# A fused attention and channel-mix kernel: its input transposes replaced by normalising with tokens in columns, and a q-k projection moved by one step

## The chip, the cores and the metric

The kernel runs on one core of one Trainium2 chip. The metric is device time in microseconds (us) of one launch: 510.67 us, the median of three runs (510.35 to 511.33).

## The reference

The input x is 16 batches of 256 tokens of 128 features, all fp32. The output is x + attention(xn) + mix(xn), where xn is the layer norm of x over its features.

```python
xn = (x - mean(x)) / sqrt(var(x) + 1e-5)
# attention: 16 heads of 64, causal
qkv = einsum('bse,ehd->bshd', xn, qkv_w) + qkv_b
q, k, v = split(qkv, 3)
probs = softmax(where(tril, q @ k^T / 8, very_negative))
attn = einsum('bqhd,hde->bqe', probs @ v, out_w) + out_b
# channel mix: xp is xn shifted by one token, zero in front
xr = mu_r * xn + (1 - mu_r) * xp ; xk = mu_k * xn + (1 - mu_k) * xp
mix = sigmoid(xr @ W_r^T) * (relu(xk @ W_k^T)**2 @ W_v^T)
```

## The kernel before, in words

**Steps.** A batch is four steps (t = 0 to 3), each of four heads, that is two pairs of heads. `Fori` runs the batches 1 to 14; batch 0, four steps ahead of it and the last batch are written out. Each engine has a program of its own, and semaphores tie them together; the order of the work on an engine is the order in which its `step_work` calls the helpers, written out by hand. Two batches overlap: step s makes the scores of its own four heads (`score_pair`, L513), turns the probabilities of the step before (`turn_head`, L527, twelve fp32 transposes on TensorE), and on odd steps multiplies the probabilities of two earlier steps with the values (`pv_work`, L589).

**Side jobs.** The table JOBS gives each step four more jobs for TensorE (`side_work`, L457): q-k projections of a pair of heads ("qk", six products of 256 columns, each operand split into a high and a low fp32r part), blocks of values ("v", three products of 512 columns), the channel mix ("mix_rk", six products; "mix_v", three) and the transposes of the next batch's normalised input ("xT", two fp32 transposes, L472). They write the two PSUM banks `ps_side0` and `ps_side1`; BANKS says which. A job waits until the job before it in its bank has been copied out (L464 to L466): q-k jobs by ScalarE's two `activation` calls (L681), values by L687, mix_rk by L696 and L697.

```python
JOBS = ((("qk", 2), ("qk", 3), ("v", 0), ("v", 1)),
        (("qk", 4), ("qk", 5), ("qk", 6), ("mix_rk",)),
        (("qk", 7), ("v", 2), ("v", 3), ("xT",)),
        (("qk", 0), ("qk", 1), None, ("mix_v",)))
BANKS = ((1, 0, 1, 0), (0, 1, 0, 1), (0, 1, 0, 1), (0, 1, None, 0))
```

**A step on each engine.** TensorE, step 0 or 2: scores, job 0, job 1, output projection of two steps (twelve products into `ps_out`), job 2, transposes of four heads, job 3. Step 1 or 3: scores, probabilities times values into `ps_attn` and then into `ps_side1`, job 0, transposes, jobs 1 to 3. In an odd step job 1 writes `ps_side1` again, and `follows_values` (L463) makes it wait for `attnT_split`: VectorE must have taken the low part (`attn_lo`, L827) out of that bank. VectorE in an odd step (`step_with_values`): mask and maximum of four heads (`top_head`, L798), `split_x` (L877), low part of `ps_attn`, reciprocal and normalisation of head 0 (L808, L815), reciprocal of head 1, low part of `ps_side1`, three copies of turned probabilities (`copy_head`, L824), reciprocal of head 2, late work, `statistics` (two `bn_stats` at L853, two `bn_aggr` at L859) and normalisation of head 2. ScalarE does the exponentials (L705), the high parts (L720), the copies out of the side jobs and one head's copy (L715). GpSimd normalises heads 1 and 3 (L381) and does small work of the channel mix.

**The input's path.** For the next batch, SyncE loads x with tokens in rows into `x_in` (L334) once `xn` has been made of the old one. Step 1: VectorE's statistics; GpSimd adds eps (`var_eps`, L389) and takes the power -0.5 (`rstd`, L392). Step 2: VectorE makes `xn` (L886), TensorE transposes it into `ps_side1` at the end of the step (L472), ScalarE copies it to `xnT` (L692) and, as fp32r, to `xnT_hi` (L693). Step 3: VectorE makes `xnT_lo` (L877). The residual x is loaded once more with tokens in columns (`x_res`, L342).

Of the kernel before, what the change touches and what calls it, by code (L numbers as in the profile page):

```python
# [39 lines left out]
JOBS = ((("qk", 2), ("qk", 3), ("v", 0), ("v", 1)),  # L40
        (("qk", 4), ("qk", 5), ("qk", 6), ("mix_rk",)),
        (("qk", 7), ("v", 2), ("v", 3), ("xT",)),
        (("qk", 0), ("qk", 1), None, ("mix_v",)))

BANKS = ((1, 0, 1, 0), (0, 1, 0, 1), (0, 1, 0, 1), (0, 1, None, 0))
VALUES_BANK = 1
AHEAD = {(2, "xT"), (3, "qk")}
KINDS = ("mix_rk", "mix_v", "qk", "v", "xT")

# [107 lines left out]

def build(nc, x, xT, qkv_w, qkv_b, out_w, out_b, w_r, w_k, w_v, mu_r, mu_k, outT):
    with ExitStack() as ctx:
        def sb(name, shape, dt=F32):  # L160
# [25 lines left out]
        x_in = sb("x_in", [P, QB, E])  # L186
        stats = sb("stats", [P, QB, 6])
        mean_var = sb("mean_var", [P, QB, 2])
        var_eps = sb("var_eps", [P, QB])
        rstd = sb("rstd", [P, QB])  # L190
        xn = sb("xn", [P, QB, E])
        xnT = sb("xnT", [E, 1 + TOKENS])
        xnT_hi, xnT_lo = sb("xnT_hi", [E, TOKENS], F32R), sb("xnT_lo", [E, TOKENS], F32R)
# [53 lines left out]
        var_done = sem("var_done")  # L247
        rstd_done = sem("rstd_done")
        xn_done = sem("xn_done")
        xnT_done = sem("xnT_done")  # L250
# [35 lines left out]

        side_free = {"xT": xnT_hi_done, "qk": qk_ready, "v": v_ready, "mix_rk": relu_done, "mix_v": gated_done}

# [32 lines left out]
        def _(sync):  # L321
# [9 lines left out]
            def step_work(s):  # L331
                if s.t == 0 and s.batch(1):
                    wait(sync, xn_done, s.count(1, 1))
                    sync.dma_start(x_in[:], rows(s, 1)).then_inc(x_in_loaded, 16)  # L334
                if s.number() == START:
                    load_weights()
                if s.t == 2 and s.batch(-1):
                    wait(sync, y_done, s.count(1, 0))
                    sync.dma_start(outT[:, columns(s, -1)], y[:]).then_inc(y_free, 16)
                if s.t == 2 and s.batch():  # L340

                    sync.dma_start(x_res[:], xT[:, columns(s, 0)]).then_inc(x_res_loaded, 16)  # L342
# [5 lines left out]
        def _(pool):  # L348
# [36 lines left out]
            def step_work(s):  # L385
                norm_head(s.back(1), 3)
                if s.t == 1 and s.batch(1):
                    wait(pool, mean_done, s.count(1, 2))
                    pool.tensor_tensor(var_eps[:], mean_var[:, :, 1], eps[:], ALU.add).then_inc(var_done, 1)  # L389
                    wait(pool, var_done, s.count(1, 2))  # L390
                    wait(pool, xn_done, s.count(1, 1))
                    pool.tensor_tensor(rstd[:], var_eps[:], rsqrt_exp[:], ALU.pow).then_inc(rstd_done, 1)  # L392
                if s.t == 2 and s.batch():
                    wait(pool, relu_done, s.count(1, 1))
                    pool.tensor_tensor(k_act[:], k_relu[:], k_relu[:], ALU.mult).then_inc(k_act_done, 1)
                    if not s.first_batch():
                        pool.tensor_tensor(k_act_hi[:], k_relu[:], k_relu[:], ALU.mult).then_inc(k_act_hi_done, 1)
                if s.t == 3 and s.batch(1):
                    wait(pool, xnT_done, s.count(1, 2))
# [41 lines left out]
        def _(pe):  # L441
# [15 lines left out]
            def side_work(s, i):  # L457
# [5 lines left out]
                if s.follows_values(i):  # L463
                    wait(pe, attnT_split, s.waiting()[1].groups())  # L464
                elif last.has_job(n):
                    wait(pe, side_free[JOBS[last.t][n][0]], last.job(n))  # L466
                    if s.number() == -1 and JOBS[last.t][n][0] == "xT":
                        pe.wait_ge(xnT_done, 1)
                if kind == "xT":
                    wait(pe, xn_done, s.job(i))  # L470
                    for b in range(QB):
                        mm = pe.transpose(out[:, b * P:(b + 1) * P], xn[:, b, :], ident[:])  # L472
                elif kind == "qk":
                    if s.number() is not None and s.number() < STEPS:
# [29 lines left out]
                elif kind == "mix_v":  # L504
# [3 lines left out]
                    else:  # L508
                        wait(pe, k_act_split, s.count(1, 0))
                        mm = split_product(out[:, 0:TOKENS], [w[:] for w in mix_w[2]], (k_act_hi[:], k_act_lo[:]))  # L510
                mm.then_inc(side_done[kind], 1)

            def score_pair(s, j):  # L513
# [87 lines left out]
            def step_work(s):  # L601
# [11 lines left out]
                else:  # L613
# [10 lines left out]
                    side_work(s, 3)  # L624
                if s.number() == -2:
                    products_of_zeros(WARM_UP[1])

# [31 lines left out]
        def _(act):  # L659
# [11 lines left out]
            def side_work(s, i):  # L671
# [11 lines left out]
                elif kind == "v" and s.number() != 0:  # L683
# [3 lines left out]
                    act.copy(v[:, b, half * V_COLS:(half + 1) * V_COLS], out[:]).then_inc(v_ready, 1)  # L687
                elif kind == "xT":
                    if not s.first_input():
                        wait(act, mix_done, s.count(1, 1))  # L690
                        wait(act, xnT_split, s.count(1, 1))
                        act.copy(xnT[:, 1:], out[:, 0:TOKENS]).then_inc(xnT_done, 1)  # L692
                    act.copy(xnT_hi[:], out[:, 0:TOKENS]).then_inc(xnT_hi_done, 1)  # L693
                elif kind == "mix_rk":
# [27 lines left out]
            def plain_step(s):  # L722
# [14 lines left out]
                exp_head(s, 3)  # L737
                side_work(s, 3)

            def step_with_values(s):  # L740
# [42 lines left out]
        def _(dve):  # L783
# [65 lines left out]
            def statistics(s):  # L849
                if s.t == 1 and s.batch(1):  # L850
# [4 lines left out]
                    wait(dve, stats_done, s.count(1, 2))  # L855
                    wait(dve, xn_done, s.count(1, 1))
                    dve.memset(clear[:, GROUP:GROUP + 1], 0.0)
# [9 lines left out]
            def split_x(s):  # L867
                if s.t == 3 and s.batch(1):
                    wait(dve, xnT_hi_done, s.count(1, 2))
                    if s.first_input():  # L870

                        dve.tensor_tensor(xnT_lo[:], ps_side[BANKS[2][3]][:, 0:TOKENS], xnT_hi[:].bitcast(F32),
                                          ALU.subtract).then_inc(xnT_split, 1)
                        dve.wait_ge(mask_parts, 3)
                        dve.tensor_copy(xnT[:, 1:], ps_side[BANKS[2][3]][:, 0:TOKENS]).then_inc(xnT_done, 1)
                    else:
# [3 lines left out]
            def normalise(s):  # L880

                if s.t == (1 if s.first_input() else 2) and s.batch(1):
                    wait(dve, rstd_done, s.count(1, 2))
                    wait(dve, side_done["xT"], s.count(1, 1))
                    for b in range(QB):
                        last = dve.tensor_scalar(xn[:, b, :], x_in[:, b, :], mean_var[:, b, 0:1], rstd[:, b:b + 1],  # L886
                                                 ALU.subtract, ALU.mult)
                    last.then_inc(xn_done, 1)
# [37 lines left out]
            def step_with_values(s):  # L926
# [5 lines left out]
                top_head(s, 3)  # L932
                split_x(s)
                split_attn(first, ps_attn)
                invert_head(s, 0)
# [7 lines left out]
                late_work(s)  # L943
                statistics(s)
                norm_head(s, 2)
# [68 lines left out]
```

## Time and profile before

| | |
|---|---|
| median of three runs | 510.67 us |
| the profiled execution | 510.56 us, of which the span from the first to the last instruction is 508.8 us |
| busy: TensorE matmuls, weight loads | 499.2 us (98%), 434.2 us (85%) |
| busy: VectorE, ScalarE, GpSimd | 446.0 us (88%), 436.6 us (86%), 224.2 us (44%) |
| traffic | 8.78 MB, 17 GB/s |

PE is TensorE's matmuls, PEld its weight loads, DVE VectorE, ACT ScalarE, POOL GpSimd, SP SyncE. Matmuls overlap in the record, so 98% busy does not say that the array does useful work for 98% of the time; the distance between the starts of two matmuls says what one costs. Where a row has "[0.22 <-ACT qk L681]", the engine sat idle for that long before it and was released by that instruction. A row "x2" merges neighbouring instructions.

### The profile page before, as it was taken

The numbers are of one execution on the slowest core, as the hardware profiler recorded it, in microseconds if no ns is written. First come the engines' busy times: TensorE is split into PE (matmuls) and PEld (weight loads), VectorE is DVE, ScalarE is ACT, GpSimd is POOL, SyncE is SP. The second block draws the span as 40 slices with busy tenths as digits, with TensorE's granted clock in tenths as the row PEclk, the third lists the DMA queues.
The fourth block names the chain that finished last, engine by engine and source line by source line (L and its number), as shares of the span: only waits on it lengthen the run. The fifth ranks groups of instructions, "written<-read, shape, count | busy, mean of one in ns | idle before, by whom it ended". The sixth has DMA issues, their size and how long they took to land.

```text
span 508.8 us, 16163 instructions
## 1 busy us (share of the span) xinstructions
PE 499.2 (98%) x4377; PEld 434.2 (85%) x4377; DVE 446.0 (88%) x2266; ACT 436.6 (86%) x1542; POOL 224.2 (44%) x420
## 2 busy tenths in 40 slices
PE   8999999999999999999999999999999999999997
PEld 8878888888888888888888888888888888888886
DVE  5899898998989899898998989989898998989976
ACT  5898898888898888998988988888988889988884
POOL 5764544435442444434345434354424444343431
DMA  6000000101001010010100001010010100100000
GB/s 212 3 12 2 22 12 0 31 0 31 0 0 31 0 31 0 0 31 0 31 0 21 10 0 31 0 31 0 0 31 0 31 0 0 31 0 21 2 23 12
DMA packets 11599, 8.78 MB, mean 17 GB/s; under 512 B 1472, under 2 KB 11072, under 8 KB 11584
## 3 DMA queue, kind: packets, MB, share of 16 engines
q1 hardware_dynamic: 11008, 8.59, 5.6%
q8 instruction: 7, 0.11, 0.1%
q10 hardware_dynamic: 576, 0.01, 0.1%
q14 instruction: 8, 0.07, 0.1%
HBM read 6.50 MB, written 2.10 MB: 17 GB/s over the span
## 4 chain that ended last, share of the span: by engine, by line
PE 86%; ACT 8%; issue 3%; DVE 2%; POOL 0%; ACTq 0%; DVEq 0%; POOLq 0%
PE ps_side L453 28%; PE ps_head L523 18%; PE ps_head L537 12%; PE ps_out L453 9%; PE ps_attn L577 9%; PE ps_side L577 8%; ACT probs L705 4%; ACT qk L681 3%; ACT probsT L715 1%; PE ps_attn L444 1%; PE ps_side L472 1%; DVE probsT L824 1%; DVE probs L815 0%; ACT attnT_hi L720 0%; DVE scores L798 0%
## 5 line engine op out<-in xcount | busy, mean ns | idle before, releaser
L705 ACT ACTIVATE probs<-scores,neg_top 128x128 f32<-128x128 f32 (+1 forms) x512 | 228.8, 451 | 55.2 <-DVE neg_top L798 55.2
L381 POOL TENSOR_TENSOR probs<-probs,inv_total 128x128 f32<-128x128 f32 (+1 forms) x256 | 124.7, 508 | 201.1 <-DVE inv_total L808 200.9
L798 DVE CUSTOM_DVE_ANT_0 scores<-ps_head,mask 128x128 f32<-128x128 f32 (+1 forms) x512 | 152.8, 353 | 23.9 <-issue 23.9
L824 DVE COPY probsT<-ps_head 128x384 f32<-128x384 f32 x191 | 97.6, 553 | 20.9 <-PE ps_head L537 17.5
L681 ACT ACTIVATE qk<-ps_side,bias 128x256 f32<-128x256 f32 x256 | 106.0, 466 | 5.6 <-PE ps_side L453 4.9
L523 PE MATMUL ps_head<-qk 64*128 64x256 f32 (+1 forms) x1024 | 103.4, 339 | 1.3 <-ACT probsT L715 1.0
L523 PEld LDWEIGHTS ps_head<-qk 64*128 64x128 f32 x1024 | 84.9, 186 | 21.1 <-DVE probsT L824 5.1
L705 ACT ACTIVATION_READ_ACCUMULATOR probs<-scores,neg_top 128x1 f32 x512 | 99.0, 193 | 0.0
L537 PE MATMUL ps_head<-ident,probs 128*128 128x128 f32 x768 | 94.4, 273 | 0.0
L537 PEld LDWEIGHTS ps_head<-ident,probs 128*128 128x128 f32 x768 | 86.6, 141 | 4.4 <-issue 0.2
L815 DVE TENSOR_SCALAR probs<-probs,inv_total 128x128 f32<-128x128 f32 (+1 forms) x256 | 86.4, 380 | 2.9
L577 PE MATMUL ps_attn<-probsT,v 128*64 128x256 f32 (+1 forms) x512 | 48.7, 332 | 0.1
L577 PE MATMUL ps_side<-probsT,v 128*64 128x256 f32 x504 | 46.4, 326 | 0.0
L453 PE MATMUL ps_side<-xnT_hi,wq_hi 128*128 128x256 f32 x128 | 44.7, 349 | 0.6 <-ACT qk L681 0.5
L577 PEld LDWEIGHTS ps_attn<-probsT,v 128*64 128x64 f32 x512 | 31.7, 136 | 13.3 <-DVE probsT L824 0.3
L798 DVE DVE_READ_ACCUMULATOR2_ANT neg_top<- 128x1 f32 x512 | 42.1, 82 | 0.0
L577 PEld LDWEIGHTS ps_side<-probsT,v 128*64 128x64 f32 x504 | 33.0, 137 | 9.2 <-issue 0.2
L808 DVE RECIPROCAL inv_total<-total 128x2 f32<-128x2 f32 x256 | 40.1, 157 | 0.0
L453 PE MATMUL ps_out<-attnT_hi,wo_hi 128*128 128x256 f32 x128 | 36.3, 283 | 0.0
L453 PE MATMUL ps_out<-attnT_hi,wo_lo 128*128 128x256 f32 x128 | 36.1, 282 | 0.0
L453 PE MATMUL ps_side<-xnT_hi,wq_lo 128*128 128x256 f32 x128 | 36.1, 282 | 0.0
L453 PE MATMUL ps_out<-attnT_lo,wo_hi 128*128 128x256 f32 x128 | 36.1, 282 | 0.0
(115 smaller groups left out, 937.6 us busy)
## 6 DMA issues: line engine op xcount, KB each, us to landing
x_in<-x SPq DMA_DIRECT2D x16, 128.0 KB, 2.2
x_res<-xT SPq DMA_DIRECT2D x16, 128.0 KB, 2.3
outT<-y SPq DMA_DIRECT2D x16, 128.0 KB, 1.8
wqkv<-qkv_w SPq DMA_DIRECT2D x4, 384.0 KB, 5.9
wo<-out_w SPq DMA_DIRECT2D x1, 512.0 KB, 8.5
mix_wr<-w_r SPq DMA_DIRECT2D x1, 64.0 KB, 7.3
mix_wk<-w_k SPq DMA_DIRECT2D x1, 64.0 KB, 7.0
mix_wv<-w_v SPq DMA_DIRECT2D x1, 64.0 KB, 7.5
```

The costliest lines, as they stand in the source:

```text
L381: last = pool.tensor_tensor(block_probs, block_probs, inv_total[:, k, b:b + 1].to_broadcast([P, width]), ALU.mult)
L444: pe.matmul(ps_attn[:, 0:P], y[:, 0:P], y[:, P:TOKENS], start=True, stop=True)
L453: mm = pe.matmul(out, weights[a], acts[b], start=first and n == 0, stop=last and n == len(parts) - 1)
L523: mm = pe.matmul(ps_head[2 * j + n][:, cols], qk[at, pair, b * P:(b + 1) * P], qk[at, pair, TOKENS:TOKENS + (b + 1) * P], start=True, stop ...
L537: mm = pe.transpose(ps_head[k][:, cols], probs[:, u.t % 2, k, cols], ident[:])
L577: mm = pe.matmul(out[at, queries], v[:, b, h * D:(h + 1) * D], probsT[:, u.t, 2 * j + n, cols], start=(b == 0), stop=(b == QB - 1))
L681: last = act.activation(qk[:, p, cols], out[:, cols], ACT.Identity, bias=bias[:, n, p:p + 1])
L705: last = act.activation(probs[:, s.t % 2, k, cols], scores[:, k, cols], ACT.Exp, bias=neg_top[:, k, b:b + 1], scale=-1.0, accum_out=total[ ...
L798: last = dve.tensor_tensor_reduce(scores[:, k, cols], ps_head[k][:, cols], mask[:, cols], -D ** -0.5, HIGHEST, ALU.add, ALU.min, neg_top[: ...
L808: dve.reciprocal(inv_total[:, k, :], total[:, k, :]).then_inc(inv_done, 1)
L815: last = dve.tensor_scalar(block_probs, block_probs, inv_total[:, k, b:b + 1], None, ALU.mult)
L824: dve.tensor_copy(probsT[:, u.t, k, :], ps_head[k][:, 0:CAUSAL]).then_inc(probsT_dve, 1)
```

## The change

The input's transposes go for all batches but the first. x is now loaded a second time with tokens in columns (`x_next`). The means and the inverse deviations of the 256 tokens (`mean_var`, two numbers a token, the power written over the variance) go to a DRAM tensor and come back broadcast to all 128 partitions (`moments_all`). GpSimd subtracts the mean and multiplies by the inverse deviation over 128 x 256 elements, in step 2. ScalarE makes `xnT_hi` from the result at the end of step 2. VectorE's `statistics` moves ahead of the first `attn_lo` in odd steps, and its `xn` goes. The q-k job of pair 6 moves from step 1 to step 2, and the banks change with it. The diff, less the declarations of tensors and semaphores:

```diff
@@ -38,14 +38,14 @@
...
 JOBS = ((("qk", 2), ("qk", 3), ("v", 0), ("v", 1)),
-        (("qk", 4), ("qk", 5), ("qk", 6), ("mix_rk",)),
-        (("qk", 7), ("v", 2), ("v", 3), ("xT",)),
+        (("qk", 4), ("qk", 5), None, ("mix_rk",)),
+        (("qk", 6), ("qk", 7), ("v", 2), ("v", 3)),
         (("qk", 0), ("qk", 1), None, ("mix_v",)))
 
-BANKS = ((1, 0, 1, 0), (0, 1, 0, 1), (0, 1, 0, 1), (0, 1, None, 0))
+BANKS = ((1, 0, 1, 0), (0, 1, None, 0), (1, 0, 1, 0), (0, 1, None, 0))
 VALUES_BANK = 1
-AHEAD = {(2, "xT"), (3, "qk")}
-KINDS = ("mix_rk", "mix_v", "qk", "v", "xT")
+AHEAD = {(3, "qk")}
+KINDS = ("mix_rk", "mix_v", "qk", "v")
 
@@ tensors @@
+        x_next = sb("x_next", [E, TOKENS])
+        moments_all = sb("moments_all", [E, P, QB, 2])
+        centred = sb("centred", [E, TOKENS])
+        mean_all, rstd_all = (moments_all[:, :, :, n].rearrange("e p b -> e b p") for n in range(2))
@@ -284,7 +296,7 @@
...
 
-        side_free = {"xT": xnT_hi_done, "qk": qk_ready, "v": v_ready, "mix_rk": relu_done, "mix_v": gated_done}
+        side_free = {"qk": qk_ready, "v": v_ready, "mix_rk": relu_done, "mix_v": gated_done}
 
@@ -330,8 +342,19 @@
...
                 if s.t == 0 and s.batch(1):
-                    wait(sync, xn_done, s.count(1, 1))
+                    if s.number() == 0:
+                        sync.wait_ge(xn_done, 1)
+                    wait(sync, stats_done, s.count(1, 1))
                     sync.dma_start(x_in[:], rows(s, 1)).then_inc(x_in_loaded, 16)
+                    if not s.first_input():
+                        wait(sync, centred_done, s.count(1, 0))
+                        sync.dma_start(x_next[:], xT[:, columns(s, 1)]).then_inc(x_next_loaded, 16)
+                if s.t == 1 and s.batch(1) and not s.first_input():
+                    wait(sync, rstd_done, s.count(1, 2))
+                    sync.dma_start(moments, mean_var[:]).then_inc(moments_out, 16)
+                    wait(sync, moments_out, s.count(16, 16))
+                    wait(sync, xnT_done, s.count(1, 1))
+                    sync.dma_start(moments_all[:], moments.partition_broadcast(P)).then_inc(moments_in, 16)
                 if s.number() == START:
@@ -388,13 +411,25 @@
...
                     wait(pool, var_done, s.count(1, 2))
-                    wait(pool, xn_done, s.count(1, 1))
-                    pool.tensor_tensor(rstd[:], var_eps[:], rsqrt_exp[:], ALU.pow).then_inc(rstd_done, 1)
+                    pool.tensor_tensor(mean_var[:, :, 1], var_eps[:], rsqrt_exp[:], ALU.pow).then_inc(rstd_done, 1)
                 if s.t == 2 and s.batch():
...
                         pool.tensor_tensor(k_act_hi[:], k_relu[:], k_relu[:], ALU.mult).then_inc(k_act_hi_done, 1)
+                if s.t == 2 and s.batch(1) and not s.first_input():
+                    wait(pool, x_next_loaded, s.count(16, 16))
+                    wait(pool, moments_in, s.count(16, 16))
+                    pool.tensor_tensor(centred[:].rearrange("e (b p) -> e b p", b=QB),
+                                       x_next[:].rearrange("e (b p) -> e b p", b=QB), mean_all,
+                                       ALU.subtract).then_inc(centred_done, 1)
+                    wait(pool, centred_done, s.count(1, 1))
+                    wait(pool, mix_done, s.count(1, 1))
+                    wait(pool, xnT_split, s.count(1, 1))
+                    pool.tensor_tensor(xnT[:, 1:].rearrange("e (b p) -> e b p", b=QB),
+                                       centred[:].rearrange("e (b p) -> e b p", b=QB), rstd_all,
+                                       ALU.mult).then_inc(xnT_done, 1)
                 if s.t == 3 and s.batch(1):
@@ -464,13 +499,10 @@
...
                     wait(pe, side_free[JOBS[last.t][n][0]], last.job(n))
-                    if s.number() == -1 and JOBS[last.t][n][0] == "xT":
-                        pe.wait_ge(xnT_done, 1)
-                if kind == "xT":
-                    wait(pe, xn_done, s.job(i))
-                    for b in range(QB):
-                        mm = pe.transpose(out[:, b * P:(b + 1) * P], xn[:, b, :], ident[:])
-                elif kind == "qk":
+                elif s.number() == -1 and i == 1:
+                    pe.wait_ge(xnT_done, 1)
+                if kind == "qk":
                     if s.number() is not None and s.number() < STEPS:
@@ -509,6 +541,12 @@
...
                 mm.then_inc(side_done[kind], 1)
+            def first_xT():
+                pe.wait_ge(xn_done, 1)
+                for b in range(QB):
+                    mm = pe.transpose(ps_side[1][:, b * P:(b + 1) * P], xn[:, b, :], ident[:])
+                mm.then_inc(first_xT_done, 1)
 
@@ -623,6 +661,7 @@
...
                 if s.number() == -2:
+                    first_xT()
                     products_of_zeros(WARM_UP[1])
@@ -685,12 +724,6 @@
...
                     act.copy(v[:, b, half * V_COLS:(half + 1) * V_COLS], out[:]).then_inc(v_ready, 1)
-                elif kind == "xT":
-                    if not s.first_input():
-                        wait(act, mix_done, s.count(1, 1))
-                        wait(act, xnT_split, s.count(1, 1))
-                        act.copy(xnT[:, 1:], out[:, 0:TOKENS]).then_inc(xnT_done, 1)
-                    act.copy(xnT_hi[:], out[:, 0:TOKENS]).then_inc(xnT_hi_done, 1)
                 elif kind == "mix_rk":
@@ -736,6 +769,15 @@
...
                 side_work(s, 3)
+                if s.t == 2 and s.batch(1):
+                    if s.first_input():
+                        act.wait_ge(first_xT_done, 1)
+                        act.copy(xnT_hi[:], ps_side[1][:, 0:TOKENS]).then_inc(xnT_hi_done, 1)
+                    else:
+                        wait(act, side_done["v"], s.count(STEPS, STEPS))
+                        wait(act, xnT_done, s.count(1, 2))
+                        act.copy(xnT_hi[:], xnT[:, 1:]).then_inc(xnT_hi_done, 1)
 
@@ -853,7 +895,8 @@
...
                     wait(dve, stats_done, s.count(1, 2))
-                    wait(dve, xn_done, s.count(1, 1))
+                    if not s.first_input():
+                        wait(dve, moments_out, s.count(16, 0))
                     dve.memset(clear[:, GROUP:GROUP + 1], 0.0)
@@ -869,21 +912,19 @@
...
 
-                        dve.tensor_tensor(xnT_lo[:], ps_side[BANKS[2][3]][:, 0:TOKENS], xnT_hi[:].bitcast(F32),
+                        dve.tensor_tensor(xnT_lo[:], ps_side[1][:, 0:TOKENS], xnT_hi[:].bitcast(F32),
                                           ALU.subtract).then_inc(xnT_split, 1)
                         dve.wait_ge(mask_parts, 3)
-                        dve.tensor_copy(xnT[:, 1:], ps_side[BANKS[2][3]][:, 0:TOKENS]).then_inc(xnT_done, 1)
+                        dve.tensor_copy(xnT[:, 1:], ps_side[1][:, 0:TOKENS]).then_inc(xnT_done, 1)
                     else:
...
             def normalise(s):
-                if s.t == (1 if s.first_input() else 2) and s.batch(1):
+                if s.t == 1 and s.first_input():
                     wait(dve, rstd_done, s.count(1, 2))
-                    wait(dve, side_done["xT"], s.count(1, 1))
                     for b in range(QB):
-                        last = dve.tensor_scalar(xn[:, b, :], x_in[:, b, :], mean_var[:, b, 0:1], rstd[:, b:b + 1],
+                        last = dve.tensor_scalar(xn[:, b, :], x_in[:, b, :], mean_var[:, b, 0:1], mean_var[:, b, 1:2],
                                                  ALU.subtract, ALU.mult)
@@ -931,6 +972,7 @@
...
                 split_x(s)
+                statistics(s)
                 split_attn(first, ps_attn)
@@ -941,7 +983,6 @@
...
                 late_work(s)
-                statistics(s)
                 norm_head(s, 2)
```

## Rows read from the trace of the kernel before

**Rows 1.** The page: span and the busy time of TensorE.
```profile
span 508.8 us, 16163 instructions
PE 499.2 (98%) x4377; PEld 434.2 (85%) x4377; DVE 446.0 (88%) x2266; ACT 436.6 (86%) x1542; POOL 224.2 (44%) x420
```

**Rows 2.** Windows, steps 1, 2, 3, 0: length, busy PE, PEld, DVE, ACT, POOL; clock, DMA.
```profile
229.51:238.62 9.11, 8.89 (x85) 7.58 (x85) 8.45 (x42) 7.52 (x27) 3.11 (x6) 1.00 0.00 0
238.62:245.38 6.76, 6.76 (x55) 6.07 (x54) 4.95 (x29) 6.29 (x23) 4.78 (x10) 1.00 0.00 0
245.38:252.95 7.57, 7.57 (x76) 6.44 (x75) 7.52 (x38) 6.33 (x24) 2.52 (x5) 1.00 0.17 52
252.95:260.38 7.43, 7.43 (x60) 6.57 (x59) 6.64 (x34) 6.99 (x27) 2.91 (x5) 1.00 0.00 0
```

**Rows 3.** The waits: who waited for whom, microseconds in total, times, longest.
```profile
PEld ps_side L453 <- ACT qk L681: 7.7, 17, 0.7
```

**Rows 4.** Timeline of PE: start, length, and the idle time before it in brackets.
```profile
235.81 0.36 PE L453 MATMUL ps_side<-xnT_hi,wq_hi 128*128 128x256 f32 x1
...
237.71 0.39 PE L453 MATMUL ps_side<-x_mix_hi,mix_w_hi 128*128 128x256 f32 x1 [0.22 <-ACT qk L681]
237.94 0.28 PE L453 MATMUL ps_side<-x_mix_lo,mix_w_hi 128*128 128x256 f32 x1
...
240.13 0.38 PE L453 MATMUL ps_side<-xnT_hi,wq_hi 128*128 128x256 f32 x1
...
245.07 0.38 PE L472 MATMUL ps_side<-ident,xn 128*128 128x128 f32 x2
...
251.71 0.37 PE L453 MATMUL ps_side<-xnT_hi,wq_hi 128*128 128x256 f32 x1
...
252.50 0.28 PE L453 MATMUL ps_side<-k_act_hi,mix_w_hi 128*128 128x256 f32 x1
...
254.61 0.39 PE L453 MATMUL ps_side<-xnT_hi,wq_hi 128*128 128x256 f32 x1
```

**Rows 5.** Timeline of DVE in step 1.
```profile
229.72 1.53 DVE L815 TENSOR_SCALAR probs<-probs,inv_total 128x128 f32<-128x128 f32 x2
...
233.51 0.68 DVE L827 TENSOR_TENSOR attnT_lo<-ps_attn,attnT_hi 128x512 fp32r<-128x512 f32 x1
...
234.29 0.55 DVE L815 TENSOR_SCALAR probs<-probs,inv_total 128x128 f32<-128x128 f32 x2
...
234.83 0.68 DVE L827 TENSOR_TENSOR attnT_lo<-ps_side,attnT_hi 128x512 fp32r<-128x512 f32 x1
...
236.88 0.47 DVE L853 BATCH_NORM_STATS2 stats<-x_in 128x6 f32<-128x128 f32 x2
...
237.56 0.52 DVE L815 TENSOR_SCALAR probs<-probs,inv_total 128x128 f32<-128x128 f32 x2
```

**Rows 6.** Timeline of POOL in steps 1 and 2.
```profile
229.63 1.28 POOL L410 TENSOR_TENSOR x_mix_lo<-x_mix,x_mix_hi 128x512 fp32r<-128x512 f32 x1
...
237.72 0.20 POOL L389 TENSOR_TENSOR var_eps<-mean_var,eps 128x2 f32<-128x2 f32 x1 [4.78 <-DVE mean_var L859]
237.99 0.69 POOL L392 TENSOR_TENSOR rstd<-var_eps,rsqrt_exp 128x2 f32<-128x2 f32 x1
...
241.90 0.62 POOL L397 TENSOR_TENSOR k_act_hi<-k_relu 128x256 fp32r<-128x256 f32 x1
243.67 0.97 POOL L381 TENSOR_TENSOR probs<-probs,inv_total 128x128 f32<-128x128 f32 x2 [1.15 <-DVE inv_total L808]
```

**Rows 7.** DMA issues: operation, count, size, and median us to landing.
```profile
x_in<-x SPq DMA_DIRECT2D x16, 128.0 KB, 2.2
...
mu<-mu_k ACTq DMA_DIRECT2D x1, 0.5 KB, 4.4
```

**Rows 8.** Timeline of ACT in steps 1 and 3.
```profile
236.82 0.84 ACT L681 ACTIVATE qk<-ps_side,bias 128x256 f32<-128x256 f32 x2
...
246.13 0.38 ACT L693 CAST xnT_hi<-ps_side 128x256 fp32r<-128x256 f32 x1
247.48 0.40 ACT L705 ACTIVATE probs<-scores,neg_top 128x128 f32<-128x128 f32 x1 [0.96 <-DVE neg_top L798]
```

More of the change, by code:

```diff
@@ L158, in build @@
 def build(nc, x, xT, qkv_w, qkv_b, out_w, out_b, w_r, w_k, w_v, mu_r, mu_k, outT):
+    moments = nc.dram_tensor("moments", (P, QB, 2), F32).ap()
     with ExitStack() as ctx:
@@ L189, in build @@
         var_eps = sb("var_eps", [P, QB])
-        rstd = sb("rstd", [P, QB])
         xn = sb("xn", [P, QB, E])
+        x_next = sb("x_next", [E, TOKENS])
+        moments_all = sb("moments_all", [E, P, QB, 2])
+        centred = sb("centred", [E, TOKENS])
+        mean_all, rstd_all = (moments_all[:, :, :, n].rearrange("e p b -> e b p") for n in range(2))
         xnT = sb("xnT", [E, 1 + TOKENS])
@@ L248, in build @@
         rstd_done = sem("rstd_done")
+        moments_out = sem("moments_out")
+        moments_in = sem("moments_in")
+        x_next_loaded = sem("x_next_loaded")
+        centred_done = sem("centred_done")
+        first_xT_done = sem("first_xT_done")
         xn_done = sem("xn_done")
```

## The prediction

> **What bounds the kernel now.** I read the page first: the profiled execution took 510.56 us with a span of 508.8 us, so 1.8 us lie outside the span; it is 0.1 us under the median of the runs, and I take its time as the base. TensorE's matmuls are busy for 98% of the span [rows 1]. That is not yet a bound, since overlapping matmuls hide short stops. So I cut one batch in the middle into its four steps, each from TensorE's first score to the next step's, and took the window view [rows 2]. The granted clock is 1.00 in all four (the upper level, 2.4 GHz). The steps take 9.11, 6.76, 7.57 and 7.43 us, 30.87 us together, and in that time VectorE is busy for 27.6 us and ScalarE for 27.1 us. So TensorE sets the pace and the others have 3 to 4 us a batch to spare, but only on average: where a TensorE job waits for a bank, the engine that empties it is on the path. The view of waits shows such a place: q-k evacuation by ScalarE, 7.7 us of weight-load idleness in 17 waits [rows 3]. The timeline shows where: mix_rk of step 1 writes the bank that qk5 wrote, and starts at 237.71 when ScalarE's copy (236.82 + 0.84 = 237.66) is done [rows 4, 8]. I measure every change below by TensorE's starts in this batch and then multiply.
>
> **TensorE's work in step 1.** Up to qk5 at 235.81 nothing changes. From there to the next scores at 238.62 it takes 2.81 us now: qk5, qk6, the stop, mix_rk. Afterwards it is qk5 and mix_rk, and mix_rk writes bank 0, which was emptied of qk4 before the transposes, so the stop goes. A q-k job behind transposes costs 0.79 us (251.71 to 252.50), mix_rk 0.80 us: it takes 238.62 - 237.71 = 0.91 us now, of which 0.23 us lie between the first two products (237.71, 237.94) because of the restart, where products that follow one another cost some (0.91 - 0.23 - 0.09) / 5 = 0.12 us [rows 4]; the 0.09 us are an estimate, from step 3, whose three products take 0.45 us to the next scores (252.50 to 252.95), 3 x 0.12 and 0.09. So 1.60 us in place of 2.81: **-1.21 us** in step 1, before any new wait.
>
> **TensorE's work in step 2.** Its list becomes that of step 0 (q-k, q-k, output, values, transposes, values). Step 0 takes 7.43 us, of which its scores take 254.61 - 252.95 = 1.66 us, against 240.13 - 238.62 = 1.51 us in step 2: the second pair of step 0 waits for a q-k copy that step 2 does not have so late, since mix_rk lies between. So 7.43 - 0.15 = 7.28 us, against 6.76 now: **+0.52 us** [rows 2, 4]. In it the two transposes go (245.07 to 245.38, 0.31 us, and some 0.08 us of change of kind before them), and a q-k job comes. Steps 3 and 0 keep their lists. Together -0.69 us a batch; with the third decimals of the starts it is 0.70, which I use.
>
> **The wait that comes in.** `statistics` moves from behind the copies, where VectorE then idles before the next step, to ahead of the first `attn_lo`. From its first instruction to the next one on the queue it takes 237.56 - 236.88 = 0.68 us [rows 5]. Queued behind it are both `attn_lo`, reciprocals, head 0's normalisation and three copies. VectorE does these without a gap from 233.51 to the end of the second `attn_lo`, 234.83 + 0.68 = 235.51. That instruction frees `ps_side1`, for which qk5 waits, and qk5 starts at 235.81: its cover is 0.30 us, less the 0.05 us from a release to a start (237.66 to 237.71). With 0.68 us more it is ready at 236.19 + 0.05 = 236.24, so qk5 starts **0.43 us** late, every batch that has a successor. The new step 2 starts at 238.62 - 1.21 + 0.43 = 237.84, and its second pair of scores half of 1.51 us later, at 238.59. The copies behind, which end before the statistics now start, end by 236.88 + 0.68 = 237.56 and cost nothing while that cover of 1 us is there. ScalarE's copy of qk5 ends 1.85 us after the job's start (237.66 - 235.81), so at 238.09, 0.5 us before its scores. The bounds of this term: 0 if something lets VectorE start step 1 earlier, and 0.43 + 0.69 = 1.12 if GpSimd's whole power instruction is added (below).
>
> **The input's path.** `var_eps` starts 0.84 us after the first statistics and the power ends at 237.99 + 0.69 = 238.68, 1.80 us after them [rows 5, 6]; with statistics at 233.51 it is done at 235.31. Then a DMA out (128 rows of 16 bytes, 2 KB) and one back (256 KB), in order, each waited for on SyncE's queue. No row has either. The nearest are 2.2 us (128 KB in) and, as the upper end, 4.4 us (0.5 KB at the start, behind others) [rows 7]: 4.4 to 8.8 us; I take 5.5, the lower row with something for twice the bytes and the hand-over on the queue. So the moments are in at 240.8 (239.7 to 244.1). GpSimd reaches them behind k_act_hi, which ended at 241.90 + 0.62 = 242.52 and stays about 4 us behind the start of step 2, 241.7. Two passes over 128 x 256 cost 0.62 us each by that row (they read numbers 16 bytes apart; the upper end is 1.28 us, the pass over 512), so `xnT` stands at about 243.0. ScalarE needs it after the values' copy, at the start of step 3 (245.1) + 0.9, and its next exponential is due 2.10 us into step 3 (247.48 - 245.38) [rows 8]: three microseconds of cover. In GpSimd's queue behind the passes is the normalisation of head 1, at 243.67 now, and at 5.1 us of the step or later afterwards too; its result is wanted by the transposes of step 3, which end at 251.71. Cost on the path: **0**; without that cover each late microsecond is one of the batch's. SyncE's waits hold back the output's and the residual's DMAs of step 2, which wait for `y` at the end of that step anyway: 0. `x_next` is one more load of 128 KB a batch (2.2 us, where the traffic is 17 GB/s): 0. VectorE loses `xn`, ScalarE a copy of 128 x 256, both off the path: 0.
>
> **The sum.** Fourteen batches (1 to 14) gain 0.70 - 0.43 = 0.27 us: 3.8 us. Batch 0 has no values to clear from `ps_side1` in step 1, so it gains 0.70 us (an estimate, between 0 and 1.2, since its weights arrive late). The last batch has neither statistics nor transposes: 0.70 - 0.31 - 0.08 = 0.3 us. Together 4.8 us: 510.56 - 4.8 = **505.8 us**, 0.9% less. The transposes alone would be 15 x 0.39 = 5.9 us; the bank's stop is worth as much, and the new wait takes more than half.
>
> **Rivals.** *GpSimd's power holds VectorE up.* At 229.72 two L815 took 1.53 us, while GpSimd ran L410 up to 229.63 + 1.28 = 230.91; the pair takes 0.55 us elsewhere, and it ended 0.34 us after L410 [rows 5, 6]. So a large pass on GpSimd blocks this VectorE form. Against it: `var_eps` (237.72) fell into a pair of L815 (237.56 to 238.08, 0.52 us) and cost it nothing. The power now falls on 234.62 to 235.31 and the moved L815 pair on 234.29 + 0.68 = 234.97: if it blocks like L410, the pair ends at 235.31 + 0.34 = 235.65 and not at 235.52, 0.13 us later, fourteen times: 1.8 us, **507.6 us**. The row of the same shape, two numbers a partition, says no block, and I follow it. The Trainium skill ("SBUF — State Buffer", Who interferes with whom) has the two engines share a pair of ports that the first comer holds for its whole instruction, whatever its size; by that rule it is this rival.
>
> *The moments come too late*, the slower side. The place is ScalarE's `xnT_hi` at the head of step 3, in front of all its exponentials. It decides from the point where the two DMAs take more than 246.8 (the start of step 3 + 2.1, less 0.38 for the copy) - 1.3 - 235.3 = 10.2 us. Beyond that, each microsecond is one of a batch: at 11.2 us the batch loses 1 - 0.27 us, 505.8 + 14 = **519.8 us**. For it: 256 KB read by 128 partitions from the same 2 KB, which no row shows, and completions waited for twice. Against it: even two of the slowest small landing make 8.8 us.
>
> *The wait does not bind*: VectorE catches up by 0.4 us in step 1: 505.8 - 6.0 = **499.8 us**. Against it: the chain of 233.51 to 235.51 has no gap to give. *The gain is eaten elsewhere* (say the scores of steps 2 or 3 now wait for a copy, 0.3 us a batch): **510 us**. *The change does not do what it says*: no case, the transposes are in the program's text only for the first input.
>
> **Chances.** A measurement of this kernel can tell 0.2%, 1.0 us, from no change. The forecast 0.52, the power 0.25, no wait 0.06, eaten elsewhere 0.08, late moments 0.09. The first three are faster by more than that: 0.83; same 0.08; slower 0.09. The range takes in the forecast with the first batch's bounds (505.3 to 506.5) and half a product's length of error a batch either way (1 us or so), the power's rival with the same, and the gain eaten elsewhere: 503.0 to 510.0. Outside are no wait and late moments, 0.15, and what the bounds of each case leave out.
>
> **What would show it.** In the profile after: step 1 of 8.3 us and step 2 of 7.3 us; mix_rk without an idle time before it; qk5 of step 1 idle for some 0.4 us, released by VectorE's L827 or what stands for it; 0.13 us more and a L815 pair of 0.7 us if the power blocks; GpSimd's two passes some 4 us into step 2, with the moments landed before. It would be wrong if step 3 begins with ScalarE waiting for `xnT`, if steps 3 or 0 grow, or if qk5 follows the transposes without a gap.

## The result and the profile after

The changed kernel takes 504.46 us (median of four runs, 504.17 to 504.58) against 510.61 us of the kernel before in the same comparison: a ratio of 0.9876 (95% interval 0.9859 to 0.9894), 1.2% faster. The profiled execution has a span of 502.7 us, 6.1 us less than before. The page's head and its busy times:

```profile
span 502.7 us, 16188 instructions
PE 493.7 (98%) x4347; PEld 427.2 (85%) x4347; DVE 450.5 (90%) x2236; ACT 432.8 (86%) x1527; POOL 249.7 (50%) x450
```

TensorE's share is again 98%, as it would be for any order of this work; the steps say more. The same window view as [rows 2], one batch in the middle, steps 1, 2, 3 and 0 (length, busy PE, PEld, DVE, ACT, POOL; clock, DMA):

```profile
227.11:235.47 8.36, 8.14 (x79) 6.82 (x78) 8.21 (x41) 6.38 (x22) 4.19 (x8) 1.00 0.01 0
235.47:242.72 7.25, 7.25 (x60) 6.46 (x59) 5.80 (x30) 7.25 (x28) 5.39 (x9) 1.00 0.20 36
242.72:250.25 7.53, 7.53 (x77) 6.44 (x76) 7.26 (x37) 6.30 (x22) 2.57 (x6) 1.00 0.23 70
250.25:257.63 7.38, 7.38 (x60) 6.52 (x59) 6.64 (x34) 6.95 (x27) 2.86 (x5) 1.00 0.00 0
```

Against 9.11, 6.76, 7.57 and 7.43 us that is -0.75, +0.49, -0.04 and -0.05: 30.52 us a batch in place of 30.87. The view of waits has lost the row of [rows 3], 7.7 us behind ScalarE's q-k copy, which is now 0.5 us. A new one stands in its place, once for each batch from 1 to 14:

```profile
PEld ps_side L488 <- DVE attnT_lo L869: 6.5, 14, 0.5
...
PEld ps_side L488 <- ACT qk L720: 0.5, 1, 0.5
```

TensorE's timeline shows where it stands, behind the transposes of step 1 (from 232.16), and that mix_rk now follows qk5 without a gap:

```profile
232.16 1.47 PE L575 MATMUL ps_head<-ident,probs 128*128 128x128 f32 x12
233.86 0.39 PE L488 MATMUL ps_side<-xnT_hi,wq_hi 128*128 128x256 f32 x1 [0.22 <-DVE attnT_lo L869]
...
234.55 0.28 PE L488 MATMUL ps_side<-xnT_hi,wk_lo 128*128 128x256 f32 x1
234.67 0.28 PE L488 MATMUL ps_side<-x_mix_hi,mix_w_hi 128*128 128x256 f32 x1
```

qk5 starts 233.86 - 227.11 = 6.75 us into step 1, where it was 235.81 - 229.51 = 6.30. VectorE in that step (statistics first, then the chain that frees the bank):

```profile
231.15 0.47 DVE L895 BATCH_NORM_STATS2 stats<-x_in 128x6 f32<-128x128 f32 x2
...
231.83 0.66 DVE L869 TENSOR_TENSOR attnT_lo<-ps_attn,attnT_hi 128x512 fp32r<-128x512 f32 x1
...
232.59 0.55 DVE L857 TENSOR_SCALAR probs<-probs,inv_total 128x128 f32<-128x128 f32 x2
...
233.13 0.67 DVE L869 TENSOR_TENSOR attnT_lo<-ps_side,attnT_hi 128x512 fp32r<-128x512 f32 x1
```

The last one ends at 233.80, and TensorE starts at 233.86. GpSimd in steps 1 and 2, and the two new DMAs (operation, count, size, us to landing):

```profile
231.99 0.20 POOL L412 TENSOR_TENSOR var_eps<-mean_var,eps 128x2 f32<-128x2 f32 x1 [1.40 <-DVE mean_var L902]
232.26 0.69 POOL L414 TENSOR_TENSOR mean_var<-var_eps,rsqrt_exp 128x2 f32<-128x2 f32 x1
...
239.32 0.88 POOL L424 TENSOR_TENSOR centred<-x_next,moments_all 128x256 f32<-128x256 f32 x1
240.28 0.87 POOL L430 TENSOR_TENSOR xnT<-centred,moments_all 128x256 f32<-128x256 f32 x1
241.10 0.97 POOL L404 TENSOR_TENSOR probs<-probs,inv_total 128x128 f32<-128x128 f32 x2
242.03 0.74 POOL L450 TENSOR_TENSOR k_act_lo<-k_act,k_act_hi 128x256 fp32r<-128x256 f32 x1
```

```profile
moments_all<-moments SPq DMA_DIRECT2D x15, 256.0 KB, 3.9
...
moments<-mean_var SPq DMA_DIRECT2D x15, 2.0 KB, 1.4
```

The power (232.26 to 232.95) lies over the first 0.36 us of the L857 pair, and the pair takes its usual 0.55 us. `xnT` stands at 241.15, 5.7 us into step 2. ScalarE comes to it at 243.41, without a wait.

### The profile page after: what moved, and what is told of

Same layout as the page of the kernel before. It is cut to its first block, busy times and chain, and to the rows that moved or that the text cites. A ratio compares the mean times of both kernels' runs of the same rounds, so it can differ in the third digit from the quotient of the medians.

```text
span 502.7 us, 16188 instructions
## 1 busy us (share of the span) xinstructions
PE 493.7 (98%) x4347; PEld 427.2 (85%) x4347; DVE 450.5 (90%) x2236; ACT 432.8 (86%) x1527; POOL 249.7 (50%) x450
## 4 chain that ended last, share of the span: by engine, by line
PE 74%; DVE 16%; issue 7%; ACT 1%; POOL 1%; DVEq 1%; ACTq 0%; POOLq 0%
PE ps_side L488 27%; PE ps_head L561 15%; PE ps_head L575 12%; PE ps_out L488 9%; PE ps_attn L615 5%; PE ps_side L615 5%; DVE scores L840 4%; DVE attnT_lo L869 3%; DVE probsT L866 3%; DVE probs L857 2%; DVE neg_top L840 1%; DVE stats L895 1%; PE ps_attn L479 1%; DVE inv_total L850 1%; ACT probs L738 1%
## 5 line engine op out<-in xcount | busy, mean ns | idle before, releaser
L404 POOL TENSOR_TENSOR probs<-probs,inv_total 128x128 f32<-128x128 f32 (+1 forms) x256 | 124.7, 509 | 214.0 <-DVE inv_total L850 214.0
L866 DVE COPY probsT<-ps_head 128x384 f32<-128x384 f32 x191 | 98.7, 551 | 21.5 <-PE ps_head L575 17.8
L857 DVE TENSOR_SCALAR probs<-probs,inv_total 128x128 f32<-128x128 f32 (+1 forms) x256 | 98.8, 428 | 3.4
L488 PEld LDWEIGHTS ps_side<-xnT_hi,wq_hi 128*128 128x128 f32 x128 | 23.9, 187 | 15.9 <-DVE attnT_lo L869 6.5
```

Source lines behind the costliest of these rows:

```text
L404: last = pool.tensor_tensor(block_probs, block_probs, inv_total[:, k, b:b + 1].to_broadcast([P, width]), ALU.mult)
L488: mm = pe.matmul(out, weights[a], acts[b], start=first and n == 0, stop=last and n == len(parts) - 1)
L857: last = dve.tensor_scalar(block_probs, block_probs, inv_total[:, k, b:b + 1], None, ALU.mult)
L866: dve.tensor_copy(probsT[:, u.t, k, :], ps_head[k][:, 0:CAUSAL]).then_inc(probsT_dve, 1)
```

## The experiments

All start from the changed kernel. "Steps" are TensorE's lengths of steps 1, 2, 3 and 0 of batches in the middle.

| run | median us | steps, us | a batch |
|---|---|---|---|
| before | 510.6 | 9.11, 6.76, 7.57, 7.42 | 30.87 |
| changed | 504.46 | 8.36, 7.24, 7.53, 7.38 | 30.52 |
| e1_stats_last | 499.13 | 7.88, 7.24, 7.53 to 8.06, 7.37 | 30.02 to 30.55 |
| e2_stats_between | 499.81 | 7.88, 7.24, 7.53 to 7.95, 7.38 | 30.03 to 30.45 |
| e3_jobs_back | 515.12 | 9.54, 6.59, 7.64, 7.38 | 31.17 |
| e4_two_transposes | 507.35 | 8.36, 7.46, 7.53, 7.38 | 30.73 |
| e5_pool_order | 497.73 | 7.88, 7.24, 7.53, 7.37 | 30.02 |
| e6_big_pass | 511.08 | 8.87, 7.24, 7.53, 7.37 | 31.01 |
| e7_second_power | 505.58 | 8.34, 7.27, 7.55, 7.42 | 30.57 |
| e8_late_moments | 508.89 | 8.36, 7.24, 7.53 to 8.30, 7.38 | 30.51 to 31.29 |
| e9_jobs_back_no_wait | 507.69 | 9.06, 6.59, 7.65, 7.37 | 30.67 |
| e10_shared_bank | 521.34 | 9.53, 7.21, 7.51, 7.37 | 31.63 |

**e1_stats_last**: the statistics put back to the end of odd steps.

```diff
-                statistics(s)
                 split_attn(first, ps_attn)
...
                 late_work(s)
+                statistics(s)
                 norm_head(s, 2)
```

> The changed kernel with the statistics back at the end of the odd steps. Theory A (the 0.44 us between the transposes and qk5 of step 1 is VectorE's statistics, and the moments have cover): step 1 takes 7.90 us in place of 8.36, 14 batches gain 6.4 us, 498.0 us. The statistics then start 7.4 us into step 1, the power ends 1.3 us into step 2, the two DMAs take 5.35 us and the two passes 1.8 us, so xnT stands 8.4 us after the start of step 2, and ScalarE's next exponential is due at 8.9: it just fits. Theory B (the moments are late now): ScalarE waits at the head of step 3 and part of the gain is lost, 499 to 504 us. Theory C (the wait is not the statistics'): 504.5 us, no change.

499.13 us, a ratio of 0.9772 (0.9756 to 0.9788). Step 1 falls to 7.88 us in every batch: the wait was the statistics', theory A. But step 3 takes 7.53 us in some batches and up to 8.06 in others, and ScalarE now waits for `xnT` in 14 batches, 11.8 us in all:

```profile
ACT xnT_hi L780 <- POOL xnT L430: 11.8, 14, 1.5
```

This looks like theory B, but the two do not go together batch by batch. Where ScalarE waited 1.0 us, step 3 kept its 7.53 us; where it waited 0.4 to 0.5 us, step 3 took 7.92 to 8.06. What is long in the long ones is VectorE's normalisation pair at the end of step 2, and the next run shows why.

**e2_stats_between**: the statistics between the second `attn_lo` and the copies.

```diff
-                statistics(s)
                 split_attn(first, ps_attn)
...
                 split_attn(second, ps_side[VALUES_BANK])
+                statistics(s)
                 copy_head(s, 0)
```

> The statistics behind both attn_lo but ahead of the three copies. Theory A: 498.0 us as in e1_stats_last, with 1.5 us more cover for the moments, since the copies have about 0.5 us to spare before the second pair of scores. Rival: the copies are late for the scores of step 2, step 1 longer by up to 0.3 us, 498 to 502 us.

499.81 us (0.9791, 0.9775 to 0.9807). The copies were not late, but step 3 is as irregular as in e1, although the moments leave 1.4 us sooner and ScalarE waits for `xnT` in no batch. So that wait is not the cause. VectorE and then GpSimd at the end of step 2 (from 263.04) of a batch whose step 3 took 7.95 us:

```profile
270.75 1.49 DVE L857 TENSOR_SCALAR probs<-probs,inv_total 128x128 f32<-128x128 f32 x2
272.16 0.28 DVE L840 CUSTOM_DVE_ANT_0 scores<-ps_head,mask 128x128 f32<-128x128 f32 x1
```

```profile
270.43 0.97 POOL L404 TENSOR_TENSOR probs<-probs,inv_total 128x128 f32<-128x128 f32 x2
271.36 0.72 POOL L450 TENSOR_TENSOR k_act_lo<-k_act,k_act_hi 128x256 fp32r<-128x256 f32 x1
```

The pair that takes 0.55 us elsewhere takes 1.49: head 1's normalisation and k_act_lo, queued behind the late passes, lie over it (a row x2 of L404 is a product over 128 x 128 and one over 128 x 256). VectorE then reaches the scores' maxima, `xnT_lo` and the low parts late, and TensorE waits for `xnT_lo` (14 times, 4.4 us of weight-load idleness).

**e3_jobs_back**: jobs and banks as before, nothing in the transposes' place.

```diff
-        (("qk", 4), ("qk", 5), None, ("mix_rk",)),
-        (("qk", 6), ("qk", 7), ("v", 2), ("v", 3)),
+        (("qk", 4), ("qk", 5), ("qk", 6), ("mix_rk",)),
+        (("qk", 7), ("v", 2), ("v", 3), None),
...
-BANKS = ((1, 0, 1, 0), (0, 1, None, 0), (1, 0, 1, 0), (0, 1, None, 0))
+BANKS = ((1, 0, 1, 0), (0, 1, 0, 1), (0, 1, 0, None), (0, 1, None, 0))
```

> Only the jobs and banks put back (qk6 in step 1, nothing in the transposes' old place): the normalisation in columns alone. By the pricing of the prediction the transposes' 0.39 us are all gain and the new wait costs 0.44: 30.9 us a batch, 510 us. Rival: the transposes hid VectorE's copies; in the last batch of the kernel before, which has none, the step from its scores to the next took 6.62 us in place of 6.76 and the scores after it 0.22 us more. Then the removal gains 0.14 - 0.22 and not 0.39: 31.3 us a batch, 516 us.

515.12 us, slower than the kernel before (1.0092, 1.0075 to 1.0108): 31.17 us a batch, nearer to the rival's 31.3 than to 30.9.

**e4_two_transposes**: two transposes into `ps_side1` for nothing, at the end of step 2.

```diff
+                if s.t == 2 and s.batch(1) and not s.first_input():
+                    wait(pe, v_ready, s.job(2))
+                    for b in range(QB):
+                        pe.transpose(ps_side[1][:, b * P:(b + 1) * P], xn[:, b, :], ident[:])
```

> The changed kernel with two transposes of 128 x 128 for nothing at the end of step 2, behind the values. If TensorE sets the pace there, they cost 0.31 us each batch, 4.4 us for 14 batches: 508.9 us. If step 3 waits for VectorE's copies anyway, they are hidden: 504.5 us.

507.35 us, 2.9 us more. Step 2 grows by 0.22 us: the transposes take 0.31, but the values ahead of them take 0.09 less (0.79 us to the next work for 0.88), it seems because the change of kind to the scores is then behind the transposes. TensorE sets the pace there, at seven tenths of the price that I had put.

**e5_pool_order**: e2, and on GpSimd in step 2 k_act_lo and `norm_head(s, 1)` ahead of the two passes.

```diff
                 if s.t == 2 and s.batch():
                     wait(pool, relu_done, s.count(1, 1))
...
+                if s.t == 2 and s.batch() and not s.first_batch():
+                    wait(pool, k_act_done, s.count(1, 1))
+                    wait(pool, k_act_hi_done, s.count(1, 0))
+                    pool.tensor_tensor(k_act_lo[:], k_act[:], k_act_hi[:].bitcast(F32),
+                                       ALU.subtract).then_inc(k_act_split, 1)
+                norm_head(s, 1)
                 if s.t == 2 and s.batch(1) and not s.first_input():
                     wait(pool, x_next_loaded, s.count(16, 16))
```

> The statistics as in e2_stats_between, and on GpSimd in step 2 k_act_lo and head 1's normalisation ahead of the two passes. In e2_stats_between GpSimd's passes start 5.2 us into step 2, so what is queued behind them falls on VectorE's normalisation at 7.7 us, which took 0.7 to 0.8 us a piece in place of 0.28 and 0.35, and step 3 took up to 7.95 us in place of 7.53. Theory (that collision is all that e2 lost): the passes end by 7.4 us, step 3 takes 7.53 us in every batch, 497.4 us. Rival (the moments themselves are late): ScalarE waits for xnT, step 3 stays irregular, 498.5 to 500 us.

497.73 us (0.9746, 0.9733 to 0.9759), and every step 3 in the loop takes 7.53 us, VectorE's pair at the end of step 2 0.55. `xnT` stands 7.6 us into step 2, as late as in e2 (7.1 to 7.8), so not its lateness but the collision was what e2 lost. This version beats both kernels, by 6.7 us the changed one.

**e6_big_pass and e7_second_power**: ahead of the power in step 1, a pass over 128 x 512, or the power once more.

```diff
+                        wait(pool, mix_done, s.count(1, 1))
+                        pool.tensor_tensor(spare[:], x_mix[:], ones[:].unsqueeze(2).to_broadcast([E, 2, TOKENS]),
+                                           ALU.mult)
```

```diff
+                        pool.tensor_tensor(spare[:], var_eps[:], rsqrt_exp[:], ALU.pow)
```

> The changed kernel with a pass over 128 x 512 on GpSimd ahead of the power, its result not used. It runs from 5.15 to 6.2 us of step 1, over VectorE's pair L857 at 5.48. Theory A (a large GpSimd pass blocks this form, a power of two numbers a partition does not): the pair ends at 6.5 and not at 6.0 us, qk5 starts 0.5 us later, 511.5 us. Theory B (VectorE isn't blocked there): 504.5 us.

> The changed kernel with the power made twice, so that GpSimd is busy with powers from 5.15 to 6.5 us of step 1, over the whole of VectorE's pair L857. If only the data that stream count, the pair keeps 0.55 us and the time 504.5 us (the moments are 0.7 us later and have that cover). If any GpSimd instruction blocks, the pair ends at 6.2 or later, 0.2 to 0.8 us on fourteen batches: 507 to 515 us.

VectorE and GpSimd of e6, then of e7, around VectorE's pair in step 1:

```profile
234.84 1.06 DVE L862 TENSOR_SCALAR probs<-probs,inv_total 128x128 f32<-128x128 f32 x2
```

```profile
234.51 1.04 POOL L417 TENSOR_TENSOR spare<-x_mix,ones 128x512 f32<-128x512 f32 x1
```

```profile
233.16 0.55 DVE L860 TENSOR_SCALAR probs<-probs,inv_total 128x128 f32<-128x128 f32 x2
```

```profile
232.83 0.69 POOL L416 TENSOR_TENSOR spare<-var_eps,rsqrt_exp 128x2 f32<-128x2 f32 x1
233.48 0.77 POOL L417 TENSOR_TENSOR mean_var<-var_eps,rsqrt_exp 128x2 f32<-128x2 f32 x1
```

Under the large pass the pair takes 1.06 us, qk5 is 0.5 us later and the kernel takes 511.08 us, as theory A has it. Under two powers, which cover the pair from end to end, it takes 0.55 us, and step 1 is no longer than without. The 1.1 us that e7 takes over the changed kernel is not there: steps 2, 3 and 0 are each 0.02 to 0.04 us longer, with no wait, and step 3 of batch 0 is 0.3 us longer.

**e8_late_moments**: two more writes of `mean_var`, each waited for.

```diff
+                    for n in range(2):
+                        sync.dma_start(moments_spare, mean_var[:]).then_inc(spare_out, 16)
+                        wait(sync, spare_out, s.count(32, 16 * (n + 1)))
```

> The changed kernel with mean_var written twice more to another DRAM tensor, each waited for, ahead of the write that counts: the moments come 2.8 us later, 5.6 us into step 2. By the prediction (three microseconds of cover on ScalarE's side) nothing changes: 504.5 us. By what e2_stats_between showed, GpSimd's work queued behind the passes then falls on VectorE's pair at 7.7 us of step 2, and step 3 grows by 0.1 to 0.4 us: 506 to 510 us. If ScalarE waits for xnT as well, more.

508.89 us, 4.4 more. 2.7 of them lie in batch 0, whose step 3 goes from 7.6 to 10.3 us with ScalarE idle for 2.65 us before `xnT_hi`; there `xnT` comes 4.2 us later than in the changed kernel. The rest is step 3 in about half of the other batches, where `xnT` comes 2.0 to 4.3 us later, not 2.8 each time. Up to 2.3 us late (8.0 us into step 2), step 3 keeps 7.53 us. Beyond that it grows where VectorE's pair at 7.7 us is held up (1.22 us for 0.55 in the batch of 7.96). Only in the batch of 8.30 us, where `xnT` comes last of all, is the pair untouched, and what is left is ScalarE's wait of 1.9 us.

**e9_jobs_back_no_wait**: e3 with the order of e5 on VectorE and GpSimd. Against the kernel before, this is the normalisation in columns in place of the transposes, with the jobs where they were and without the new wait.

> e3_jobs_back with VectorE's and GpSimd's order of e5_pool_order: the jobs of the kernel before, the transposes gone, and no new wait for the statistics. What is left against the kernel before is the transposes' removal alone. By the prediction's pricing, 0.39 us a batch: 30.48 us, 504.8 us. By e3_jobs_back less the wait it had in step 1 (9.54 to 9.11 us): 30.73 us a batch, 508.6 us, since the score and copy waits that stood behind the transposes come out.

507.69 us (0.9947, 0.993 to 0.9963). Its window view, steps 1, 2, 3 and 0:

```profile
228.29:237.35 9.06, 8.81 (x85) 7.52 (x84) 8.89 (x42) 7.51 (x27) 4.15 (x8) 1.00 0.01 0
237.35:243.94 6.59, 6.58 (x53) 5.87 (x53) 4.24 (x27) 6.13 (x22) 4.66 (x8) 1.00 0.28 40
243.94:251.59 7.65, 7.65 (x75) 6.57 (x75) 7.61 (x38) 6.31 (x23) 3.37 (x6) 1.00 0.24 69
251.59:258.97 7.38, 7.38 (x60) 6.52 (x59) 6.67 (x35) 6.94 (x27) 2.85 (x5) 1.00 0.00 0
```

Step 2 loses 0.17 us, not 0.39, and step 3 is 0.08 longer: with nothing behind the transposes of the probabilities, the scores stand right behind them, and the copies of those transposes (ScalarE's ends at 243.79, VectorE's last at 244.67) have no cover. The rows, of the kernel before and then of e9:

```profile
243.76 1.47 PE L537 MATMUL ps_head<-ident,probs 128*128 128x128 f32 x12
...
246.89 1.52 PE L577 MATMUL ps_attn<-probsT,v 128*64 128x256 f32 x16
```

```profile
242.46 1.47 PE L575 MATMUL ps_head<-ident,probs 128*128 128x128 f32 x12
243.94 1.70 PE L561 MATMUL ps_head<-qk 64*128 64x256 f32 x16
245.57 1.52 PE L615 MATMUL ps_attn<-probsT,v 128*64 128x256 f32 x16
```

```profile
243.31 0.48 ACT L748 COPY probsT<-ps_head 128x384 f32<-128x384 f32 x1
```

```profile
242.99 1.68 DVE L866 COPY probsT<-ps_head 128x384 f32<-128x384 f32 x3 [1.19 <-PE ps_head L575]
```

From the first transpose of step 2 to the first product with values in step 3 it is 246.89 - 243.76 = 3.13 us with the input's transposes in between and 245.57 - 242.46 = 3.11 us without them.

**e10_shared_bank**: only mix_rk's bank put back.

```diff
-BANKS = ((1, 0, 1, 0), (0, 1, None, 0), (1, 0, 1, 0), (0, 1, None, 0))
+BANKS = ((1, 0, 1, 0), (0, 1, None, 1), (1, 0, 1, 0), (0, 1, None, 0))
```

> The changed kernel with mix_rk of step 1 writing the bank that qk5 wrote, as before the change. qk5 starts 6.74 us into step 1 and ScalarE's copy of it ends 1.85 us later, so mix_rk starts at 8.64 us and not at 7.56: 1.1 us a batch plus 0.1 for the restart, 504.5 + 14 x 1.2 + 0.9 = 522 us. If the bank's stop is worth less because something else waits by then: below 515 us. If it costs only the 0.5 us that it cost in the kernel before, 511 us.

521.34 us (1.0214, 1.0197 to 1.0231). mix_rk starts 8.63 us into step 1 and stands behind ScalarE's copy of qk5:

```profile
242.33 0.38 PE L488 MATMUL ps_side<-x_mix_hi,mix_w_hi 128*128 128x256 f32 x1 [0.93 <-ACT qk L720]
```

Without the free bank the change would be a loss of 2%.

## Why the prediction came out as it did

The forecast was 505.8 us, and the measured 504.46 us lies in its range. By its steps:

- *Step 1, -1.21 us, then +0.43.* Measured 8.36 us, forecast 8.33. The bank's stop went. e10 shows what it would cost in the new list of jobs, 1.2 us; there no qk6 lies between qk5 and mix_rk, as it did in the kernel before, and covers a part of the copy. The wait came where it was put, at 0.45 us (0.49 with the restart behind it), and e1, e2 and e5, which move nothing but the statistics on that engine, each take it away (7.88 us).
- *Step 2, +0.52 us.* Measured +0.49.
- *Steps 3 and 0, no change.* Measured -0.04 and -0.05, and this is most of what the total missed a batch. In step 3 the first q-k job no longer follows `xnT_lo` closely (from the start of the products into `ps_side1` to it, 1.45 us before and 1.40 after). In step 0 it is the pace of fp32r products: twelve q-k products take 1.53 us before and 1.50 after, 0.003 us apiece, and twelve of the output 0.001 apiece (e7, with the new order, takes 1.52 for the q-k ones). Why the builds differ is open.
- *The sum, -4.8 us; the span lost 6.1.* The 14 batches gave 14 x 0.35 = 4.9 us for 3.8. Batch 0 gave 0.5 for 0.7; the last one gave 0.6 for 0.3, the tail behind it another 0.2, and the first scores stand 0.2 us later. For the last batch the prediction took off the transposes that the last batch doesn't have, at 0.39 us, and they were not worth that.
- *The step that failed: what the transposes alone cost.* The prediction said 15 x 0.39 = 5.9 us. e9 as a whole gains 30.87 - 30.67 = 0.20 us a batch (510.51 to 507.69 us), and hardly any of it stands where the transposes were: 3.13 us there became 3.11. Some 0.1 us of it is the pace, in steps 1, 2 and 0, and 0.05 us stands in front of step 3's first q-k job. So nearly all of the transposes' time covered copies that the scores behind them wait for. Where values stand behind and cover these copies, two transposes cost 0.22 us (e4). In the sum for the batches this made no difference, since step 2 was priced as a whole by step 0, whose values give the same cover. As a claim on the transposes alone it was wrong: 0.39 us forecast, 0.02 found.
- *The power does not block VectorE.* The rival at 507.6 us falls: the pair kept 0.55 us, and e7 shows it for two powers. The row of two numbers a partition was the right one to go by. By the Trainium skill's rule ("SBUF — State Buffer", Who interferes with whom) the engine that issues first has the shared ports for its whole instruction, and the power, which was first, should have held the pair; here the measurement decides against it. For large passes this case agrees: the pair ended 0.34 us behind L410 [rows 5, 6] and 0.35 us behind the pass of e6.
- *The moments' cover.* Two DMAs and the hand-over take 5.4 us (forecast 5.5), the passes 0.88 us each (forecast 0.62, from a pass that reads one tensor; k_act_lo, which reads two, took 0.74 in the kernel before), and `xnT` stands 5.7 us into step 2 (forecast 5.2). On ScalarE's side the three microseconds of cover were there in the loop: in e1 `xnT` stood up to 9.1 us into step 2, 3.4 us later, and step 3 kept 7.53 us. That each late microsecond is one of the batch's is thus true only later still. What comes first is another thing: as soon as GpSimd's queue behind the passes comes to lie on VectorE's normalisation, 7.7 us after the start of step 2, step 3 grows (e2, and e5 without the collision). That neighbour was not in the prediction, and the changed kernel, with `xnT` at 5.7 us, stayed clear of it without the prediction having asked.

So the gain has three parts, which e9 and e5 set apart: the normalisation in columns by itself 0.20 us a batch, of which the transposes' own time is 0.02; the free bank and the values in the transposes' place another 0.65 us (30.67 to 30.02, e9 to e5); and the statistics' new place takes 0.5 of them back (30.02 to 30.52).

## What to carry to other kernels

Price a job by what stands behind it too: work at the end of a step covers the copies that the next step waits for, and taking it away gives back only what is left (here 0.02 us of 0.39; with values to cover the copies, two transposes cost 0.22). When a stage's helper moves ahead in a queue, look for the first buffer that the queue frees behind it and for how long before its user: here 0.30 us of cover against 0.68 us of statistics cost more than half of the gain, and behind that buffer's instruction they cost nothing in step 1. Then look once more at the far end of what was moved: it came later, and only the new order on GpSimd made that free. A pass moved onto GpSimd is free only if neither it nor what it pushes back falls on VectorE's SBUF-to-SBUF work.

## What the runs showed of the hardware

A GpSimd pass over 128 x 512 or 128 x 256 elements held VectorE's SBUF `tensor_scalar` until it ended (pairs of 0.55 us took 1.53 us in the kernel before, 1.49 in e2 and 1.06 in e6), while `add` and `pow` over two numbers a partition, recorded at 0.20 and 0.69 us, held it not at all, the powers not even back to back over the whole pair. GpSimd's passes over 128 x 256 that read two tensors, one of them 16 bytes apart, took 0.88 us; with two contiguous ones (k_act_lo) it was 0.74 us, before and after the change, and with one (k_act_hi) 0.62 us. A DMA of 2 KB in 128 rows of 16 bytes to DRAM landed in 1.4 us, and the broadcast of these 2 KB to 128 partitions in 3.9 us (3.1 to 4.1 in the changed kernel, up to 4.7 in e2), against 2.2 us for 128 KB of distinct rows.
